# Local-attention transformer on Trainium2: the keys' squares stored with the two heads' halves exchanged

## Chip, cores and metric

The kernel runs on all 8 cores of one Trainium2 chip (two dies of four cores). Each core computes one quarter of one batch element's output; most of the stages are computed for the whole sequence of 1024 on each core. The time is the device time in microseconds of the slowest core.

## What is computed

The reference is a stack of eight layers over x of 2 x 1024 x 128 in float32, each applied to a layernorm of x and added back: a state-space layer, a windowed-attention transformer (`_L0_ffn_ref`, two layers deep), a causal single-head attention, the same transformer again, a rotary attention of 16 heads, a sign-weight linear layer, a causal attention of 16 heads with a relative bias, and the linear layer again. The change lies in the transformer. Cut to what matters there:

```python
def l2norm(t):
    return t / jnp.clip(jnp.linalg.norm(t, axis=-1, keepdims=True), 1e-12)

def _layer(x, wqkv, qs, ksc, wo, lg, lb, w1, b1, w2, b2):
    h = shift_token(x)
    q, k, v = jnp.split(h @ wqkv, 3, axis=-1)      # 8 heads of 64 features
    q = l2norm(q) * qs
    k = l2norm(k) * ksc
    q, k = rotary_xpos(q, k)
    x = x + local_attention(q, k, v) @ wo          # window 64, one window back
    ...                                            # layernorm, gated GELU feed-forward
```

## The kernel before

Features lie on the 128 partitions and tokens on the free axis. The eight heads are taken two at a time: a *pair* n is two heads (head 0 on partitions 0 to 63, head 1 on 64 to 127) for one group of 512 tokens. Four pairs make a *unit* (c = n % 4), four units a call of the stage (two layers times two token groups), and the stage is called twice: 32 pairs, 0 to 31, in 8 units. In PSUM, banks 0 and 1 (`PROJ`) hold a pair's projected queries (j = 0) and keys (j = 1), banks 2 and 3 (`NORM`) first the norms and then, in place, the scores; banks 4 to 7 are two rings for the rest.

For each pair:

1. `project` (line 882, TensorE): queries and keys, two matmuls of 128x128 by 512 columns.
2. `evacuate` (ScalarE): line 1045 copies both banks to `xs`, line 1047 writes their squares to `sq`. The queue of SyncE waits for the copy and moves the 32-row halves of `xs` to `xw` with four DMAs (`swap`, line 812) for the rotation.
3. `rotate_own` (line 1138, VectorE, waits for the copy and for the squares) multiplies the projections by the cosines; `rotate_swapped` multiplies `xw` by the sines (line 1146) and adds (line 1149).
4. `norm` (line 891, TensorE): the sum of squares over each head's 64 rows, by a matmul with 64x64 ones (`headw`), which leaves the sum on each of 64 partitions. Four matmuls of 64 rows by 64 columns over 512 columns, for j and head h.
5. `inverse_norm` (ScalarE): Ln (line 1053) and Exp (line 1055) in place.
6. `normalise` (line 1156, VectorE): the product of inverse norm and rotated values, into `qk`.
7. `scores` (TensorE): the mask goes in by two matmuls (line 899), then line 904 adds the scores in matmuls of 64 rows by 64 columns over 128 or 64 columns; head h reads rows h and writes bank `NORM + h`, and windows of even and odd number write the lower and the upper 64 partitions.
8. `exps` (line 1060, ScalarE), then `attend` (line 927), the division (lines 1163 and 1166, VectorE), `turn` (line 936) and its copy (line 1066).

Pair n + 1's norm is issued on TensorE right behind pair n's scores and waits for `exp_done` of pair n, since both use the `NORM` banks. Pair n + 2's projection follows behind `attend(n)`, and on ScalarE `evacuate(n + 2)` comes between `inverse_norm(n + 1)` and `exps(n + 1)`. At the last pair of a unit (c = 3) the next projection, evacuation and swap are issued late, because they need the tokens that the unit before wrote. From the second unit of a call on, the unit before's output projection (line 944, at c = 0 in the same iteration as the scores of that pair), residual and shift (lines 1172 to 1176, VectorE), centring (line 951), layernorm (lines 956, 1070, 1074, 1076, 1182, 1185), hidden matmuls (line 967), GELUs (line 1082, between two table loads), gatings (line 1191) and second feed-forward matmul (line 974) run in between. `gate_hidden` stands ahead of `rotate_swapped` on VectorE at c = 2. All queues are in program order, written out by hand in the `for n` loops of `pe`, `act`, `dve` and `sp`.

Of the kernel before, what the change touches and what calls it, by code (L numbers as in the profile page):

```python
# [15 lines left out]
ACT = mybir.ActivationFunctionType  # L16
# [31 lines left out]
DEPTH, HEADS, DH, WINDOW = 2, 8, 64, 64  # L48
# [37 lines left out]
def build(nc, ins, out):  # L86
    ctx = ExitStack()
    with ctx:
# [10 lines left out]
        def sb(name, shape, dt=F32):  # L99
            return ctx.enter_context(nc.sbuf_tensor(name, shape, dt))  # L100
# [12 lines left out]
        bank = [ps[:, i, :] for i in range(8)]  # L113
# [14 lines left out]
        headw = sb("headw", [P, DH])  # L128
# [581 lines left out]
        def need(eng, signal, count):  # L710

            if count > 0:
                eng.wait_ge(signal, count)
# [9 lines left out]
        class Transformer:  # L723
# [131 lines left out]
            def pe(self, pe, k):  # L855
# [30 lines left out]
                def norm(n):  # L886
                    pe.wait_ge(self.sq_done, n + 1)
                    need(pe, self.exp_done, n)
                    for j, h in ((0, 0), (1, 1), (1, 0), (0, 1)):
                        r = slice(h * DH, (h + 1) * DH)  # L890
                        mm = pe.matmul(bank[self.NORM + j][r, :], headw[r, :], sq[r, j, :], start=True, stop=True)  # L891
                    mm.then_inc(self.norm_ready, 1)

                def scores(n):
# [86 lines left out]
                first, last = k * PAIRS, (k + 1) * PAIRS - 1  # L981
                pe.wait_ge(ln_x.normed, ln_x.count(1 + 2 * k, NG - 1))
                project(first)
                values(first // CH, 0)
                values(first // CH, 1)
                norm(first)
                project(first + 1)
                for n in range(first, last + 1):
# [10 lines left out]
                    if near(n):  # L999
                        project(n + 1)  # L1000
                        attend(n)
                        values(u + 1, 0)
                        norm(n + 1)
                        values(u + 1, 1)
                        project(n + 2)
                        continue
                    if n < last:
                        norm(n + 1)
# [20 lines left out]
            def act(self, a, k):  # L1029
# [11 lines left out]
                def evacuate(n):  # L1041
                    x = ps[:, self.PROJ:self.PROJ + 2, :]
                    a.wait_ge(self.proj_ready, n + 1)
                    need(a, self.swapped, 64 * n)
                    a.activation(xs[:, :, :], x, ACT.Copy).then_inc(self.xs_done, 1)  # L1045
                    need(a, self.norm_ready, n)
                    a.activation(sq[:, :, :], x, ACT.Square).then_inc(self.sq_done, 1)  # L1047

                def inverse_norm(n):

# [35 lines left out]
                ln_x.act(a, 1 + 2 * k)  # L1086
                first, last = k * PAIRS, (k + 1) * PAIRS - 1
                evacuate(first)
                values(first // CH, 0)
                values(first // CH, 1)  # L1090
                inverse_norm(first)
                evacuate(first + 1)
                for n in range(first, last + 1):
                    u, c = divmod(n, CH)
                    tail = u % UNITS > 0
                    exps(n)
                    if n > first:
                        turned(n - 1)
                    if tail and c == 1:
                        square_centred(u - 1)  # L1100
                    if tail and c == 2:
                        gelus(u - 1)
                    if near(n):
                        evacuate(n + 1)
                        values(u + 1, 0)
                        inverse_norm(n + 1)
                        values(u + 1, 1)
                        evacuate(n + 2)
                        continue
                    if n < last:  # L1110
                        inverse_norm(n + 1)
                    if tail and c == 1:
                        inverse_deviation(u - 1)
                    if ahead(n):
                        evacuate(n + 2)
# [1195 lines left out]
```

## Time and profile before

| | before |
|---|---|
| median of 3 runs | 1189.53 us (1137.28 to 1224.39) |
| profiled execution | 1139.73 us |
| its span, slowest core (core 1) | 1138.0 us |
| spans of the eight cores | 1125.1 to 1138.0 us |
| granted TensorE clock of the cores | 0.935 to 0.945 of 2.4 GHz |
| TensorE busy | 966.3 us (85%) |
| VectorE busy | 611.7 us (54%) |
| ScalarE busy | 544.0 us (48%) |
| the two calls of the stage | about 184 to 366 and 453 to 640 us |

The span runs from the first to the last instruction of a core. A record of a matmul is one pass; a float32 matmul leaves two. Busy time of TensorE counts a stretch once however many matmuls are in flight. The profile puts idle time down to what ended it; idle time of an engine costs something only where the chain that ended last runs through it.

### The profile page before, as it was taken

What the parts mean: (1) busy time and instruction counts of PE and PEld (TensorE: products, weight loads), DVE (VectorE), ACT (ScalarE), POOL (GpSimd) and SP (SyncE); (2) the same over time, 40 slices, a digit from 0 to 9 for tenths busy, and PEclk for the clock granted to TensorE, in tenths of its full rate; (3) what the DMA queues carried; (4) which work ended last, traced back from release to release, by engine and by line L of the source; (5) the groups of instructions that cost most, each with busy time, mean ns of one, the idle gap of its engine ahead of it and who ended that gap; (6) DMA issues with size and microseconds to landing.
All of it is one profiled execution on the core that took longest, in us unless ns stands there. A gap on an engine that the chain in (4) does not pass through costs nothing. (4 is left out here: it accounts for less than half of the span.)

```text
span 1138.0 us, 14926 instructions; the slowest of 8 cores (1125.1 to 1138.0 us)
## 1 busy us (share of the span) xinstructions
PE 966.3 (85%) x5785; PEld 485.7 (43%) x5785; DVE 611.7 (54%) x901; ACT 544.0 (48%) x745; POOL 124.5 (11%) x101
## 2 busy tenths in 40 slices
PE   4669777799999767889999777999999985799996
PEld 2335442444444223344444333622222222488885
DVE  0576663565665232556565342988888605434241
ACT  2433214566656324656677321076666762345442
POOL 1045944000000130000000030000000005000000
PEclk8788977999999889899999888999999998799999
DMA  6200005132231000331323026500000002200000
GB/s 190 102 1 1 0 1 153 39 94 68 60 89 25 14 1 9 91 92 38 89 61 71 1 73 130 83 1 1 1 1 1 1 1 84 43 2 1 2 1 8
DMA packets 20888, 48.97 MB, mean 43 GB/s; under 512 B 5465, under 2 KB 12049, under 8 KB 19473
## 3 DMA queue, kind: packets, MB, share of 16 engines
q1 hardware_dynamic: 20818, 48.01, 17.4%
q8 instruction: 47, 0.77, 0.3%
q14 instruction: 23, 0.19, 0.1%
HBM read 21.46 MB, written 1.72 MB: 20 GB/s over the span
## 5 line engine op out<-in xcount | busy, mean ns | idle before, releaser
L2050 DVE TENSOR_REDUCE ra_mx<-ps 128x1 f32<-128x512 f32 x256 | 162.1, 686 | 47.3 <-PE ps L1893 47.3
L1995 ACT ACTIVATE ra_pt<-ps 128x1024 f32<-128x1024 f32 x128 | 123.7, 1022 | 42.9 <-PE ps L1910 42.8
L1893 PE MATMUL ps<-ra_ks,ra_qs 72*128 72x512 bf16 x256 | 90.7, 385 | 8.7 <-DMA ra_ks<-parts 7.9
L1910 PE MATMUL ps<-ra_qs,ra_ks 73*128 73x512 bf16 x256 | 75.6, 380 | 4.7 <-ACT ra_pt L1995 4.5
L891 PE MATMUL ps<-sq,headw 64*64 64x512 f32 x256 | 63.6, 615 | 9.3 <-ACT pt L1060 9.3
L882 PE MATMUL ps<-hA,wl 128*128 128x512 f32 x128 | 64.8, 629 | 6.7 <-DVE nT L203 6.4
L1138 DVE TENSOR_TENSOR ab<-ps,rot 128x1024 f32<-128x1024 f32 x32 | 39.2, 1225 | 57.1 <-ACT sq L1047 37.3
L1923 PE MATMUL ps<-ra_pt,ra_vc 128*32 128x512 f32 x512 | 68.2, 605 | 0.6 <-ACT ra_pt L1995 0.6
L1424 PE MATMUL ps<-cm_qm,cm_kk 128*128 128x32 f32 (+7 forms) x256 | 55.5, 327 | 4.0 <-DVE cm_bm L1653 4.0
L1146 DVE TENSOR_TENSOR ab<-xw,rot 128x1024 f32<-128x1024 f32 x32 | 39.2, 1224 | 36.2 <-DMA xw<-xs 36.1
L1060 ACT ACTIVATE pt<-ps 128x1024 f32<-128x1024 f32 x32 | 32.8, 1026 | 52.9 <-PE ps L904 52.9
L1053 ACT ACTIVATE ps<-ps,cols 128x1024 f32<-128x1024 f32 x32 | 34.8, 1088 | 45.9 <-PE ps L891 45.9
L1537 ACT ACTIVATE cm_pt<-ps 128x64 f32<-128x64 f32 (+3 forms) x64 | 26.2, 409 | 62.8 <-PE ps L1432 62.6
L1156 DVE SCALAR_TENSOR_TENSOR qk<-ps,ab 128x1024 f32<-128x1024 f32 x32 | 39.2, 1225 | 25.5 <-ACT ps L1055 23.8
L1893 PEld LDWEIGHTS ps<-ra_ks,ra_qs 72*128 72x128 bf16 x256 | 21.0, 97 | 71.7 <-DVE ra_mx L2050 36.0
L967 PE MATMUL ps<-xcf,wl 128*128 128x512 f32 x96 | 46.7, 640 | 5.7 <-DVE xcf L1185 5.7
L1448 PE MATMUL ps<-cm_pt,cm_vc 128*128 128x32 f32 (+7 forms) x256 | 50.5, 325 | 0.0
L1424 PEld LDWEIGHTS ps<-cm_qm,cm_kk 128*128 128x128 f32 x256 | 42.4, 195 | 11.9 <-issue 8.0
L1045 ACT ACTIVATE xs<-ps 128x1024 f32<-128x1024 f32 x32 | 32.8, 1024 | 30.1 <-PE ps L882 30.1
L1865 PE MATMUL ps<-ra_wo,ident 128*128 128x256 f32 (+1 forms) x132 | 46.6, 461 | 0.0
L514 ACT ACTIVATE m_ev<-ps 128x512 f32<-128x512 f32 x32 | 19.1, 597 | 57.5 <-PE ps L400 57.5
L927 PEld LDWEIGHTS ps<-vs,pt 128*64 128x64 f32 x512 | 32.8, 139 | 26.2 <-issue 26.2
(266 smaller groups left out, 1800.6 us busy)
## 6 DMA issues: line engine op xcount, KB each, us to landing
xw<-xs SPq DMA_DIRECT2D x128, 128.0 KB, 2.3
vs<-va SPq DMA_DIRECT2D x24, 260.0 KB, 3.2
rot<-in_rot SPq DMA_DIRECT2D x2, 2048.0 KB, 15.7
wl<-in_wl SPq DMA_DIRECT2D x2, 1606.5 KB, 16.5
ra_qs<-parts SPq DMA_DIRECT2D x12, 192.0 KB
vs<-va SPq DMA_DIRECT2D x12, 130.0 KB, 3.6
parts<-ra_pc SPq DMA_DIRECT2D x6, 256.0 KB, 2.2
cm_w<-in_cm_w SPq DMA_DIRECT2D x1, 1536.0 KB, 7.2
```

What stands on the lines that cost most here:

```text
L882: mm = pe.matmul(bank[self.PROJ + j], wl[:, self.layer(u), w:w + P], hA[:, self.layer(u), u % NG * GW:(u % NG + 1) * GW], start=True, stop ...
L891: mm = pe.matmul(bank[self.NORM + j][r, :], headw[r, :], sq[r, j, :], start=True, stop=True)
L967: mm = pe.matmul(bank[b + x], wl[:, self.layer(u), w:w + P], xcf[:, :], start=True, stop=True)
L1138: v.tensor_tensor(ab[:, 0, :, :], ps[:, self.PROJ:self.PROJ + 2, :], rotl[l][:, 0, :, g * GW:(g + 1) * GW], ALU.mult).then_inc(self.rot_do ...
L1424: mm = pe.matmul(bank[e % 2][:, c0:c0 + q1 - q0], self.kk[:, n % 2, h, j * P:(j + 1) * P], self.qm[:, n % 2, h, q0:q1], start=h == 0, stop ...
L1448: mm = pe.matmul(bank[4 + u % 2][:, self.head_cols(h, q0 - base, q1 - base)], self.vc[:, n % 2, j, h, :], self.pt[:, e % 3, h * self.qw:h ...
L1865: pe.matmul(bank[6][:, 0:width], ident[:, :], self.wo[:, :, :].rearrange("p u f -> p (u f)")[:, 0:width], start=True, stop=True)
L1893: pe.matmul(bank[b], self.qs[0:self.TERMS, u, h, q0:q0 + P], self.ks[0:self.TERMS, u, h, a * GW:(a + 1) * GW], start=True, stop=True)\
L1910: mm = pe.matmul(bank[h], self.ks[0:self.TERMS + 1, u, h, j * P:(j + 1) * P], self.qs[0:self.TERMS + 1, u, h, half * GW:(half + 1) * GW], ...
L1923: mm = pe.matmul(bank[6][32 * h:32 * h + 32, :], self.vc[:, u, j, h, :], self.pt[:, e % 4, h % 2, :], start=j == 0, stop=j == TB - 1, skip ...
L1995: a.activation(self.pt[:, e % 4, :, :], ps[:, 2 * pair:2 * pair + 2, :], ACT.Exp, scale=float(RD) ** -0.5)\
L2050: v.tensor_reduce(self.mx2[:, z % 2, k:k + 1], bank[self.at("row", r)], AX_X, ALU.max).then_inc(self.max_done, 1)
```

## The change

ScalarE writes the squares of the queries as before, in one instruction of half the columns, and those of the keys in two instructions, each with the 64 partitions of one head: head 0's squares go to partitions 64 to 127 of `sq[:, 1, :]` and head 1's to partitions 0 to 63. The norms' loop takes the four matmuls in the order (j, h) = (0,0), (0,1), (1,0), (1,1). For the keys (j = 1) the rows read are those of the other half, while the output still goes to the head's own partitions, so these two matmuls use the quadrants rows 64 to 127 by columns 0 to 63 and rows 0 to 63 by columns 64 to 127. The first two matmuls write the lower and upper half of bank 2, the last two those of bank 3. The weights (`headw`) are ones everywhere. The semaphores keep their counts.

```diff
@@ -886,9 +886,10 @@
                 def norm(n):
                     pe.wait_ge(self.sq_done, n + 1)
                     need(pe, self.exp_done, n)
-                    for j, h in ((0, 0), (1, 1), (1, 0), (0, 1)):
-                        r = slice(h * DH, (h + 1) * DH)
-                        mm = pe.matmul(bank[self.NORM + j][r, :], headw[r, :], sq[r, j, :], start=True, stop=True)
+                    for j, h in ((0, 0), (0, 1), (1, 0), (1, 1)):
+                        of = h ^ j
+                        r, to = slice(of * DH, (of + 1) * DH), slice(h * DH, (h + 1) * DH)
+                        mm = pe.matmul(bank[self.NORM + j][to, :], headw[r, :], sq[r, j, :], start=True, stop=True)
                     mm.then_inc(self.norm_ready, 1)
 
                 def scores(n):
@@ -1044,7 +1045,11 @@
                     need(a, self.swapped, 64 * n)
                     a.activation(xs[:, :, :], x, ACT.Copy).then_inc(self.xs_done, 1)
                     need(a, self.norm_ready, n)
-                    a.activation(sq[:, :, :], x, ACT.Square).then_inc(self.sq_done, 1)
+                    a.activation(sq[:, 0, :], x[:, 0, :], ACT.Square)
+                    for h in range(2):
+                        to = 1 - h
+                        last = a.activation(sq[to * DH:(to + 1) * DH, 1, :], x[h * DH:(h + 1) * DH, 1, :], ACT.Square)
+                    last.then_inc(self.sq_done, 1)
 
                 def inverse_norm(n):
 
```

## Rows read from the trace of the kernel before

**Rows 1.** the view of line 891: records, min/median/max ns; then who waited for it (us, times)

```profile
L891 PE MATMUL ps<-sq,headw x256: 589/589/1111, 190.0 to 627.4; 64*64 64x512 f32 x128
...
  ACT ps L1053: 45.9, 32
```

**Rows 2.** one core of the view of the cores

```profile
core 5: 1125.1 us, clock 0.945
```

**Rows 3.** the chain that ended last, unit of pairs 28 to 31: start us, us, what

```profile
592.25 2.31 DMA xw<-xs
...
595.85 1.24 DVE ab L1149
...
597.18 1.24 DVE qk L1156
...
601.37 1.93 PE ps L891 x8
...
612.66 1.89 PE ps L891 x8
...
626.12 1.86 PE ps L891 x8
```

**Rows 4.** Time line of TensorE, starts of bursts: start us, us, engine, line, tiles, shape, count

```profile
310.48 0.65 PE L891 MATMUL ps<-sq,headw 64*64 64x512 f32 x2
...
303.36 0.34 PE L904 MATMUL ps<-qk 64*64 64x128 f32 x4
...
303.36 1.09 PE L904 MATMUL ps<-qk 64*64 64x128 f32 x32
```

**Rows 5.** Windows, line 891 alone: stretch, its us, busy (count), weight loads, clock, DMA

```profile
466.00:469.70 3.70, 3.68 (x8) 0.83 (x8) 0.50 0.02 4
```

**Rows 6.** Groups of ScalarE by shape: count, busy us, mean ns, idle before and releaser

```profile
L1047 ACT ACTIVATE sq<-ps 128x1024 f32<-128x1024 f32 x32 | 32.6, 1018 | 0.0
...
L514 ACT ACTIVATE m_ev<-ps 128x512 f32<-128x512 f32 x32 | 19.1, 597 | 57.5 <-PE ps L400 57.5
L1513 ACT ACTIVATE cm_kk<-ps 64x512 f32<-64x512 f32 x32 | 18.9, 592 | 7.3 <-PE ps L1383 6.5
```

**Rows 7.** Time line of ScalarE, two neighbours of 128x512

```profile
62.28 1.08 ACT L471 ACTIVATE m_ea<-ps 128x512 f32<-128x512 f32 x2
```

**Rows 8.** Time line of ScalarE, unit of pairs 28 to 31; in brackets the idle time before

```profile
595.41 1.09 ACT L1055 ACTIVATE ps<-ps,cols 128x1024 f32<-128x1024 f32 x1
...
600.20 1.02 ACT L1060 ACTIVATE pt<-ps 128x1024 f32<-128x1024 f32 x1 [0.36 <-PE ps L904]
...
620.45 1.03 ACT L1060 ACTIVATE pt<-ps 128x1024 f32<-128x1024 f32 x1
...
623.28 1.86 ACT L1082 ACTIVATE gl<-ps,wl 128x512 f32<-128x512 f32 x3
```

**Rows 9.** Time line of VectorE, the same unit

```profile
608.37 1.23 DVE L1138 TENSOR_TENSOR ab<-ps,rot 128x1024 f32<-128x1024 f32 x1 [0.53 <-ACT sq L1047]
609.77 0.69 DVE L1172 TENSOR_TENSOR nT<-nT,ps 128x512 f32<-128x512 f32 x1 [0.18 <-PE ps L944]
...
610.94 0.43 DVE L1176 COPY hF<-nT 64x512 f32<-64x512 f32 x1
...
625.23 0.75 DVE L1191 SCALAR_TENSOR_TENSOR uh<-ps,wl,gl 128x512 f32<-128x512 f32 x1 [3.36 <-ACT gl L1082]
626.16 1.41 DVE L1191 SCALAR_TENSOR_TENSOR uh<-ps,wl,gl 128x512 f32<-128x512 f32 x2 [0.18 <-PE ps L967]
...
628.74 1.23 DVE L1149 TENSOR_TENSOR ab<-ab 128x1024 f32<-128x1024 f32 x1
630.28 1.22 DVE L1156 SCALAR_TENSOR_TENSOR qk<-ps,ab 128x1024 f32<-128x1024 f32 x1 [0.32 <-ACT ps L1055]
```

**Rows 10.** Time line of TensorE, the same unit

```profile
611.64 1.02 PE L951 MATMUL ps<-hF,centrew 128*128 128x512 f32 x2
...
631.68 0.59 PE L899 MATMUL ps<-maskb,identb 128*128 128x512 bf16 x2
```

## Prediction

> **What bounds the kernel now.** I read four views in this order.
>
> First what the trace says of one line, the norm matmuls (line 891): 256 records, two for each of the 128 matmuls, mostly 589 ns long, and ScalarE's first operation on their result (line 1053) waited 45.9 us for them in 32 pairs [rows 1]. That is 1.43 us a pair, so the end of a norm is something the kernel waits for.
>
> Second the cores: core 5 took 1125.1 us at a granted clock of 0.945 [rows 2] and the profiled core 1 took 1138.0 us, in the same execution. Some 13 us therefore come and go with the clock alone.
>
> Third the chain that ended last, over the last unit of four pairs (28 to 31). For pair 28 it runs through the swap of halves: a DMA of 2.31 us, the rotation and its sum on VectorE, then the product (line 1156) [rows 3]. The norm of pair 28 is not in it. The norms of pairs 29, 30 and 31 are, at 601.37, 612.66 and 626.12, each for 1.86 to 1.93 us [rows 3]. The stage is one long dependency: norm, Ln, Exp, product, scores, Exp, next norm, with TensorE's other work filling the gaps. This unit stands for six of the eight; the first unit of each call has no feed-forward beside it.
>
> Fourth the time lines of TensorE, ScalarE and VectorE in that unit, for the slack of everything that the edit touches.
>
> **The change, part by part.** *The norms.* A burst is eight records in 1.93 us [rows 3], and at its start only two are in flight [rows 4]. The head picks both the 64 rows that a matmul reads and the 64 columns that it writes, so four matmuls queue two deep on two quadrants. Each is two passes over 512 columns, so a quadrant does four passes one after the other. The last record is 0.59 us long [rows 1], so the starts of the four passes lie over 1.93 - 0.59 = 1.34 us: three steps of 0.43 us and 0.05 more in the first. The scores (line 904) do use four quadrants: four records are in flight at once, and 32 passes of up to 128 columns take 1.09 us [rows 4]. Two at a time, at the quarter of 0.43 (0.107 us) that 128 columns cost, 32 passes would need over 1.7 us; four at a time need 0.86 plus the last one's tail, which fits. Those four read different moving data in each quadrant, as the new norms do. So after the change each quadrant has two passes instead of four: 1.93 - 2 x 0.43 = 1.07, plus some 0.02 for two more matmuls issued in a row, 1.09 us. **The gain is 0.84 us per norm.** Where the clock is at its lower level, a burst is 3.68 us [rows 5] and the gain doubles; it is the only such one of 32.
>
> *The squares.* One 128x1024 Square of 1018 ns becomes one of 128x512 (597 ns by a copy of this shape, line 514) and two of 64x512 (592 ns: half the partitions save nothing) [rows 6]. Neighbours overlap: two of 128x512 take 1.08, so the second adds 0.49 [rows 7]. Three take 0.59 + 2 x 0.49 = 1.57 us, and **the last square ends 0.56 us later**. No row shows ScalarE writing another half than it reads. From below, the two halves could cost as little as one 128x512 (0.49), +0.06 in all; from above, no overlap at all gives +0.76. I take 0.56, as both shapes read the same. The instruction order and the DMAs do not change: xs is copied first, so the swap does not see the squares.
>
> *Who waits for the later squares.* Norms do not: a norm is issued one pair later, behind an Exp. Two others do: the Exp of the scores (line 1060), queued behind the squares on ScalarE, and rotate_own (line 1138) on VectorE, with everything behind it.
>
> Now one unit, by its four pairs.
> - Pair 28 (first of a unit). Its Exp of the norm ends at 595.41 + 1.09 = 596.50, but the sum on VectorE ends at 597.07 and the product starts at 597.18 [rows 3, 8]. The norm gains nothing here. But TensorE goes on to values and projection 29 by 0.84 earlier, so the copy, swap and sum of pair 29 are 0.84 earlier too. The Exp of the scores at 600.20 had 0.36 us of idle time before it [rows 8]; the squares ahead of it move by -0.84 + 0.56, hidden.
> - Pair 29. Its norm starts behind that Exp, unmoved, and ends 0.84 earlier. Both what its product waits for, the norm and the swap, are 0.84 earlier: gain 0.84. So are the projection and output matmuls on TensorE.
> - Pair 30. rotate_own at 608.37 starts only 0.84 - 0.56 = 0.28 earlier and ends at 609.32; the addition behind it (609.77) therefore moves by 0.44 instead of 0.84, and the copies end at 610.93 instead of 611.37 [rows 9]. The centring matmul that waits for them would like to start at 611.64 - 0.84 = 610.80 [rows 10] and gets its data near 611.0: 0.19 lost, since the norm follows on the same queue. The norm gives another 0.84. Sum so far 0.84 + 0.65 = 1.49.
> - Pair 31. The Exp at 620.45 has no idle time before it, so it moves by 1.49 - 0.56 = 0.93 only, and so do the table load and the GELUs at 623.28 behind it [rows 8]. VectorE's first gating moves from 625.23 to 624.30 and ends at 625.05, so the pair of gatings at 626.16 moves by 1.09 [rows 9]. TensorE's hidden matmuls, fed from VectorE, move by 1.49, the norm ends 2.3 earlier, and the rotation behind the gatings becomes the last to arrive. Its sum had 0.21 spare before the product at 630.28, and the mask matmul at 631.68 another 0.12 behind that product's end of 631.50 [rows 9, 10]. The unit therefore gains 1.09 + 0.21 + 0.12 = **1.42 us, not 4 x 0.84 = 3.36**.
>
> The two units without a feed-forward beside them: pair 0 gains 0.68 (VectorE's sum had that much spare), pair 1 0.84, pair 2 nothing, as its swap is last, and pair 3 0.63 through its earlier projection, since the Exp behind the squares gives back 0.2: 2.1 us.
>
> **The sum:** 6 x 1.42 + 2 x 2.1 = 12.7 us. Against the profiled execution's own 1139.73 us this gives 1127.0 us, 1.1% less. That execution is near the lowest of the three runs shown (1137.28) and far below their median of 1189.53; I predict on the level of the profiled one.
>
> One rule speaks against the change. In the new order the head-0 and head-1 matmuls of the queries read different rows and write different halves of the same bank, next to one another; before, neighbours wrote different banks. The scores' row groups write different banks too, so [rows 4] do not settle it. The Trainium skill (PSUM — Partial Sum Buffer, "PSUM bank collisions raise a hardware error") quotes that different row tiles may not access one bank at the same time and that software must keep them apart, and reports the error as measured for the same bank and the same quarter of the partitions. By the strict reading the norms would lose their overlap (the third rival below), by the narrow one nothing changes; these are different halves of the partitions, and I take the narrow one.
>
> **The rivals.**
> - *Two at a time as before.* The bank or the shared rows let only two quadrants stream. Then a burst stays at 1.93 and the squares' 0.56 is all that is left. In a unit, rotate_own delays the centring by 0.2, the GELUs are 0.76 late, the gatings 0.6, less 0.21 spare: 0.4, and the Exp of the first pair 0.1 to 0.2 behind its 0.36 idle. Some 0.5 in 8 units is +4: 1144 us. For it: no row shows this bank pattern. Against it: the four records in flight [rows 4].
> - *Every norm pays in full.* 32 x 0.84 = 27 us, 1113 us. For it: norms are in the chain in three pairs of four [rows 3]. Against it: the sum's 0.11 us before pair 28's product and the gatings.
> - *One bank, one row group at a time, with issue in order.* The second matmul waits for the first, the third runs beside the second, the fourth waits for both: six passes instead of four, +0.86 us a norm. Pairs 29 to 31 pay it in full and pair 28 0.18 (its spare is 0.68): 2.8, with the squares' 0.5 3.3 a unit, 8 units: +26, 1166 us, slower. It decides from a burst that is 0.7 us longer than before. Eight passes in a row would give 1.7 a norm, some +50. For it: the order of the new loop. Against it: the partitions are disjoint.
>
> **How the numbers follow.** I give my forecast 0.68, two at a time 0.14, every norm in full 0.08 and the serial bank 0.10. My own case spans 1118 to 1138: the squares' bounds move it by -3 and +3, the clock of the slowest core by some 6 either way. The range of 1112 to 1148 takes in the first and second rival and leaves out the third. A measurement of this kernel can tell about 2%, or 23 us, from no change: below 1117 is faster, above 1162 slower. Faster has 0.07 of the second rival and 0.03 of my own case's edge, slower the serial bank's 0.10, and 0.80 is left for no difference.
>
> **What would show it.** Right: four records of line 891 in flight at the start of a burst, a burst of 1.09 us, line 1053's idle time down from 45.9 to about 20 us; three squares in 1.57 us; the product of a unit's first pair still behind VectorE's sum; the last product of a unit behind the gatings. Wrong: two in flight, or one; a Square of much over 592 ns that writes the other half; a stage that gains 3 us a unit; a lower granted clock in the stage, which a denser TensorE could bring.

## The result and the profile after

The changed kernel takes 0.9951 of the time of the kernel before, with a 95% interval of 0.9929 to 0.9972: 5.6 us faster (3.2 to 8.1). Medians of 19 runs each are 1133.15 us (1129.59 to 1205.76) and 1139.14 us (1135.56 to 1232.61); disturbed runs are left out of the ratio, and they are why the median of the first three runs of before lay at 1189.53. The profiled execution took 1132.36 us, with spans of 1119.5 to 1130.6 us. I had forecast 1127.0, inside 1112 to 1148. The sign and the range held; the size did not: less than half of the 12.7 us that I had worked out. The range would have held the time of no change at all as well.

The norms did what they were meant to. This is what the trace of the changed kernel says of their line (892 now; lines behind line 1051 move by 5), on core 5, the slowest:

```profile
L892 PE MATMUL ps<-sq,headw x256: 589/611/1112, 180.0 to 618.8; 64*64 64x512 f32 x128
  issue: 28.3, 24
  ACT pt L1065: 16.4, 12
  ACT sq L1051: 6.1, 8
who waited for it (us, times):
  ACT ps L1058: 17.4, 24
```

ScalarE's Ln waited 45.9 us for the norms [rows 1] and waits 17.4 now (15.6 on core 1). New is a third line, on which the norms themselves wait for the squares (6.1 us, 8 times). The time line of TensorE on core 1 shows the burst of pair 28 as it starts, and what stands around it:

```profile
584.87 0.66 PE L892 MATMUL ps<-sq,headw 64*64 64x512 f32 x4
```

```profile
582.96 1.98 PE L870 MATMUL ps<-wl,hA 128*128 128x512 f32 x4
584.87 1.09 PE L892 MATMUL ps<-sq,headw 64*64 64x512 f32 x8
586.91 1.99 PE L870 MATMUL ps<-wl,hA 128*128 128x512 f32 x4 [0.94 <-DVE otok L1171]
588.73 1.88 PE L882 MATMUL ps<-hA,wl 128*128 128x512 f32 x4
```

Four records are in flight where there were two [rows 4], and the burst lasts 1.09 us instead of 1.93 [rows 3]. But ahead of the matmul behind it, `values(u + 1, 1)` (line 870), TensorE then stands idle for 0.94 us, and what it waits for is the division of the attention's output on VectorE. In the kernel before (core 1) this division, line 1166, was over at 593.50, and the matmul started at 594.17, on the norm's end:

```profile
592.81 0.69 DVE L1166 TENSOR_TENSOR otok<-ps,rden 128x512 f32<-128x512 f32 x1
...
592.30 1.93 PE L891 MATMUL ps<-sq,headw 64*64 64x512 f32 x8
594.17 1.99 PE L870 MATMUL ps<-wl,hA 128*128 128x512 f32 x4
```

The idle time of line 870 that was put down to this was 4.9 us (6 times) before, on core 1; it is 16.6 us here (core 5; the same on core 1):

```profile
L870 PE MATMUL ps<-wl,hA x64: 591/592/697, 176.5 to 588.1; 128*128 128x512 f32 x64
  DVE otok L1171: 16.6, 12
```

The squares on ScalarE (core 1), with the copy ahead of them and what follows:

```profile
590.64 1.02 ACT L1046 ACTIVATE xs<-ps 128x1024 f32<-128x1024 f32 x1 [0.64 <-PE ps L882]
591.57 0.59 ACT L1048 ACTIVATE sq<-ps 128x512 f32<-128x512 f32 x1
592.17 1.19 ACT L1051 ACTIVATE sq<-ps 64x512 f32<-64x512 f32 x2
593.39 1.02 ACT L1065 ACTIVATE pt<-ps 128x1024 f32<-128x1024 f32 x1
```

They last from 591.57 to 593.36, 1.79 us, against 1.02 for the one of before [rows 6]: 0.78 later, not 0.56. The Exp of the scores of pair 28 had 0.36 us of idle time before it [rows 8]; now it has none. It also starts 2.75 us behind the start of the copy. In the kernel before, an Exp that followed the square directly started 1.83 us behind it (core 1):

```profile
618.62 1.03 ACT L1045 ACTIVATE xs<-ps 128x1024 f32<-128x1024 f32 x1 [0.57 <-PE ps L882]
...
620.45 1.03 ACT L1060 ACTIVATE pt<-ps 128x1024 f32<-128x1024 f32 x1
```

So such an Exp comes 0.92 us later, and not 0.78: before, it overlapped the end of the square by 0.11 us, and it does not overlap the last of the three (0.02 us behind its end). The cost of the squares is also seen on the page's row of rotate_own, before and then changed:

```profile
L1138 DVE TENSOR_TENSOR ab<-ps,rot 128x1024 f32<-128x1024 f32 x32 | 39.2, 1225 | 57.1 <-ACT sq L1047 37.3
L1143 DVE TENSOR_TENSOR ab<-ps,rot 128x1024 f32<-128x1024 f32 x32 | 39.2, 1225 | 79.3 <-ACT sq L1051 55.4
```

**A sharper measure.** The whole program's time carries several us of the clock from one execution to the next. A unit of the stage does not: from the copy of one unit's first pair to that of the next, the units that have a feed-forward beside them give the same time on all cores. Of before, this distance is 46.52 to 46.61 us in 32 readings (the four such units that another unit of the call follows, on eight cores); of after it is 46.30 to 46.34. On core 1 of the changed kernel the two ends of one reading are these rows of ScalarE's time line, 581.98 - 535.66 = 46.32:

```profile
535.66 1.02 ACT L1046 ACTIVATE xs<-ps 128x1024 f32<-128x1024 f32 x1 [1.18 <-PE ps L882]
...
581.98 1.02 ACT L1046 ACTIVATE xs<-ps 128x1024 f32<-128x1024 f32 x1 [1.21 <-PE ps L882]
```

So a unit gained 0.26 us where I had forecast 1.42. I read all experiments by this number, worked out in the same way from each run's trace (median of the 32 readings), beside the ratio. The 32 readings of a run lie within 0.21 us of each other, but for e7, whose unit of pairs 4 to 7 takes 47.12 to 47.16 on all cores; GpSimd has four scalings of a table more to do there. The two first units of the calls are not in it.

### The profile page after: what moved, and what is told of

Read it like the earlier page. It is cut to its first block and busy times, and to the rows that moved or that the text cites. A ratio compares the mean times of both kernels' runs of the same rounds, so it can differ in the third digit from the quotient of the medians.

```text
span 1130.6 us, 14990 instructions; the slowest of 8 cores (1119.5 to 1130.6 us)
## 1 busy us (share of the span) xinstructions
PE 942.5 (83%) x5785; PEld 476.0 (42%) x5785; DVE 609.8 (54%) x901; ACT 569.7 (50%) x809; POOL 124.6 (11%) x101
## 5 line engine op out<-in xcount | busy, mean ns | idle before, releaser
L892 PE MATMUL ps<-sq,headw 64*64 64x512 f32 x256 | 36.6, 643 | 16.4 <-ACT pt L1065 16.4
L192 ACT ACTIVATE lns<-ps 128x512 f32<-128x512 f32 (+1 forms) x15 | 8.7, 583 | 72.5 <-PE ps L184 72.5
```

## Experiments

| kernel | norms | squares | unit, us | ratio (95%) |
|---|---|---|---|---|
| before | two quadrants | one, ScalarE | 46.58 | 1 |
| changed | four | three, exchanged | 46.32 | 0.9951 (0.9929 to 0.9972) |
| e1 | four | one | 44.70 | 0.9852 (0.9837 to 0.9867) |
| e2 | two | three, own places | 47.56 | 1.0050 (1.0034 to 1.0066) |
| e3 | four | three, exchanged; output first | 45.71 | 0.9933 (0.9919 to 0.9947) |
| e4 | two | one; output first | 46.58 | 0.9993 (0.9981 to 1.0005) |
| e5 | four | three, from xs | 45.48 | 0.9898 (0.9809 to 0.9987) |
| e6 | four | queries ScalarE, keys GpSimd | 44.70 | 0.9841 (0.9752 to 0.9930) |
| e7 | two | queries ScalarE, keys GpSimd | 46.58 | 0.9943 (0.9868 to 1.0018) |
| e8 | two | three, full height | 46.58 | none |
| e9 | four | one, ScalarE's queue 0.76 us longer | 45.15 | none |
| e10, e12 | four | as e6, again | 44.72, 44.71 | 0.9896 (0.9789 to 1.0004), 0.9769 (0.9631 to 0.9907) |
| e11 | two | three, own places, upper first | 47.81 | none |

From e5 on, the runs of the kernel before scattered more (1136.6 to 1255 us), hence the wide intervals; the unit's time did not scatter.

**e1: the new norms with one Square.** In the changed kernel; it leaves out the exchange of the keys' halves, as e9 does:

```diff
-                    a.activation(sq[:, 0, :], x[:, 0, :], ACT.Square)
-                    for h in range(2):
-                        to = 1 - h
-                        last = a.activation(sq[to * DH:(to + 1) * DH, 1, :], x[h * DH:(h + 1) * DH, 1, :], ACT.Square)
-                    last.then_inc(self.sq_done, 1)
+                    a.activation(sq[:, :, :], x, ACT.Square).then_inc(self.sq_done, 1)
```

> The changed kernel with one 128x1024 Square per pair, in place of three instructions; the norms' loop stays the new one. It leaves out the exchange of the keys' halves, so each key head is divided by the other head's norm. My theory (A): four quadrants at once give 0.84 us a norm, and what the squares add after the copy (0.78 us in the changed kernel's trace) sends most of it back, because rotate_own, output (line 1171) and the ring for values(u+1, 1) are queued behind them. Without the longer squares a unit gains about 0.6 at its first pair, 0.84 at its second, 0.84 at its third and 0.2 to 0.3 at its last, less 0.4 of overlaps: 1.8 us, six units, and 2.2 in each first unit: 15 us, ratio 0.987 to the kernel before. Rival (B): the norms lie beside other work in most pairs and the squares cost nothing; then this is as the changed kernel, 0.995. Rival (C): the granted clock falls as TensorE has less to do; then this has the lowest clock of all and no more than 0.995.

Measured: 44.70 us a unit, 1.88 less than before, and a ratio of 0.9852, 16.8 us. The norms alone are worth three times what the change brought. Rival B falls: they are not hidden, and the squares cost. Rival C falls too: the cores' clock was 0.933 to 0.944, as before's 0.935 to 0.945. The wait at line 870 is down to 7.3 us on core 1.

**e2: the squares alone.** In the kernel before:

```diff
-                    a.activation(sq[:, :, :], x, ACT.Square).then_inc(self.sq_done, 1)
+                    a.activation(sq[:, 0, :], x[:, 0, :], ACT.Square)
+                    for h in range(2):
+                        to = h
+                        last = a.activation(sq[to * DH:(to + 1) * DH, 1, :], x[h * DH:(h + 1) * DH, 1, :], ACT.Square)
+                    last.then_inc(self.sq_done, 1)
```

> The kernel before with the squares in three instructions (one of 128x512, two of 64x512), each written to the partitions that it reads; the norms as before, two quadrants. (A): the squares alone cost: rotate_own and all behind it 0.78 us later, values(u+1, 1) 0.2, the Exp of the scores of a unit's first pair 0.6, the GELUs 0.8. About 1.0 to 1.5 us a unit: 8 to 12 us, ratio 1.007 to 1.010. (B): 1.000 to 1.002. It also settles whether the lost overlap between neighbouring squares comes from writing the other half: if so, two of 64x512 take about 1.08 us here, and the price is halved; if it comes from the shape, they take 1.20 as in the changed kernel.

Measured: 47.56 us a unit, 0.98 more, just under the 1.0 to 1.5 that A gave, and a ratio of 1.0050. B, under 1.002, falls. On the question of the overlap neither answer is the whole one. The time line of ScalarE on core 5:

```profile
594.34 0.59 ACT L1047 ACTIVATE sq<-ps 128x512 f32<-128x512 f32 x1
594.82 1.19 ACT L1050 ACTIVATE sq<-ps 64x512 f32<-64x512 f32 x2
```

The first narrow square starts 0.48 us after the wide one, but the two narrow ones take 1.19 together, no overlap. In the changed kernel the first one, too, starts 0.60 behind. This led to e8 and e11.

**e3 and e4: the output ahead of rotate_own.** At the last pair of a unit, in the changed kernel (e3) and in the kernel before (e4):

```diff
                     if near(n):
-                        rotate_own(n + 1)
                         output(n)
+                        rotate_own(n + 1)
```

> The changed kernel with output(n) ahead of rotate_own(n + 1) on VectorE at the last pair of a unit, so that values(u+1, 1) no longer waits behind the squares. (A): that matmul waited 0.94 us for output in the changed kernel's trace; up to 1.0 us in six units: 5 to 6 us less than the changed kernel, ratio 0.990 to the kernel before. ScalarE may give some of it back, as the Exp of the scores of the next pair has no idle time left before it. (B): what comes last in a unit is not this, and it is as the changed kernel, 0.995.

> The kernel before with the same exchange of output(n) and rotate_own(n + 1). (A): there output ended 0.6 us before TensorE came to values(u+1, 1), so nothing: 1.000, within 0.001. If it gains 3 us or more, the order is worth it without the change, and the third run says less of it.

Measured: e3 45.71 us a unit, 0.61 less than the changed kernel, and 0.9933; e4 46.58, nothing. So the order costs nothing before and 0.6 us a unit with the change. Of the 1.0 us that A allowed, the rest was given back: the copy of pair 29 comes 1.02 us earlier than in the changed kernel (counted from the copy of pair 28), but the Exp of the scores of pair 28 only 0.61, since it then waits for the scores again. The time lines of core 1, TensorE and ScalarE:

```profile
579.63 1.09 PE L892 MATMUL ps<-sq,headw 64*64 64x512 f32 x8
580.65 1.98 PE L870 MATMUL ps<-wl,hA 128*128 128x512 f32 x4
582.47 1.88 PE L882 MATMUL ps<-hA,wl 128*128 128x512 f32 x4
585.80 0.60 PE L900 MATMUL ps<-maskb,identb 128*128 128x512 bf16 x2 [1.45 <-DVE qk L1161]
```

```profile
581.91 1.09 ACT L1060 ACTIVATE ps<-ps,cols 128x1024 f32<-128x1024 f32 x1
582.92 1.02 ACT L1039 ACTIVATE va<-ps 128x1024 f32<-128x1024 f32 x1
584.39 1.02 ACT L1046 ACTIVATE xs<-ps 128x1024 f32<-128x1024 f32 x1 [0.45 <-PE ps L882]
```

Line 870 follows the norm without a gap, and the copy of the next pair starts 0.45 us after ScalarE is free, about as in the kernel before. What is still missing against e1 is 1.01 us a unit.

**e5: no one on VectorE waits for the squares.** In the changed kernel:

```diff
-                    a.activation(sq[:, 0, :], x[:, 0, :], ACT.Square)
+                    a.wait_ge(self.xs_done, n + 1)
+                    a.activation(sq[:, 0, :], xs[:, 0, :], ACT.Square)
...
-                        last = a.activation(sq[to * DH:(to + 1) * DH, 1, :], x[h * DH:(h + 1) * DH, 1, :], ACT.Square)
+                        last = a.activation(sq[to * DH:(to + 1) * DH, 1, :], xs[h * DH:(h + 1) * DH, 1, :], ACT.Square)
...
                     v.wait_ge(self.xs_done, n + 1)
-                    v.wait_ge(self.sq_done, n + 1)
```

> The changed kernel with the three squares read from xs in SBUF instead of from PSUM, so that rotate_own needs to wait for the copy alone and no longer for the squares. ScalarE keeps the same three squares and 0.1 to 0.2 us more for the wait for its own copy. A unit took 46.58 us before, 46.32 changed, 45.72 with the output first, 44.70 with one square. My theory (A): what is left between 45.72 and 44.70 is ScalarE's own queue (the Exp of the scores and the GELUs behind the squares), which this does not touch: 45.6 to 46.0 us a unit, ratio 0.993, no better than the run with the output first. Rival (D): the rest is also rotate_own and the additions behind it on VectorE, at the other pairs: 44.9 to 45.3 us a unit, ratio 0.988.

Measured: 45.48 us a unit, 0.84 less than the changed kernel, between the two: under A's 45.6 to 46.0 and over D's 44.9 to 45.3. The ratio, 0.9898 with its wide interval, doesn't tell them apart. The squares read from SBUF take 628 to 636 ns instead of 589 to 599 and wait for their own copy; they end 3.03 us behind the start of the copy instead of 2.72, and an Exp directly behind them starts 0.19 us later than in the changed kernel. So the true share of the wait on VectorE is larger than 0.84.

**e9: ScalarE's queue alone.** In e1, one more instruction of about the length of the difference, behind the signal (`spare` is a tile of its own, 128x800):

```diff
                     a.activation(sq[:, :, :], x, ACT.Square).then_inc(self.sq_done, 1)
+                    a.activation(spare[:, :], wl[:, 0, 0:800], ACT.Copy)
```

> The run with one whole Square per pair and the new norms' loop (its unit took 44.70 us), with one more ScalarE instruction of 128x800 behind the squares' signal, from weights into a spare tile: some 0.77 us more in ScalarE's queue, while rotate_own and the norm get the squares as early as with one square. It leaves out the exchange of the halves, and what it adds is not used. Theory (A), in two shares: of the 1.62 us that the three squares cost a unit, 0.85 went when VectorE no longer waited for them, so the other 0.77 is ScalarE's queue, and a unit takes 45.3 to 45.6 us here, ratio 0.990 to 0.992. Rival (E): the shares do not add up, since either wait covers the other: then the queue alone costs nearly nothing (44.7 to 44.9), or nearly all (46.0 and more).

Measured: 45.15 us a unit, 0.45 more than e1. It is under A's 45.3 to 45.6 and over E's low case. So both waits cost by themselves, 0.84 and 0.45 of the 1.62 us. Whether the other 0.33 appears only when both are there is not shown, since neither run stands exactly for its share. An Exp directly behind the added instruction starts 2.58 us behind the copy's start, against 2.74 in the changed kernel and 1.82 with one square, so 0.16 us of ScalarE's wait is missing here; and e5 has 0.19 us more of it than the changed kernel. Both make the sum too small. There is no ratio of its own.

**e6 and e7: the keys' squares on GpSimd.** In the changed kernel (e6; e7 is the same in the kernel before with one multiply of 128x512 in its own place; the new semaphore `sqk_done` and the four scalings that move are left out of the cut):

```diff
+                for n in range(k * PAIRS, (k + 1) * PAIRS):
+                    p.wait_ge(self.xs_done, n + 1)
+                    need(p, self.norm_ready, n)
+                    for h in range(2):
+                        to = 1 - h
+                        s = xs[h * DH:(h + 1) * DH, 1, :]
+                        p.tensor_tensor(sq[to * DH:(to + 1) * DH, 1, :], s, s, ALU.mult).then_inc(self.sqk_done, 1)
+                        p.wait_ge(self.sqk_done, 2 * n + h + 1)
...
+                    pe.wait_ge(self.sqk_done, 2 * (n + 1))
...
+                    need(a, self.sqk_done, 2 * n)
...
-                    a.activation(sq[:, 0, :], x[:, 0, :], ACT.Square)
-                    for h in range(2):
...
-                    last.then_inc(self.sq_done, 1)
+                    a.activation(sq[:, 0, :], x[:, 0, :], ACT.Square).then_inc(self.sq_done, 1)
```

> The changed kernel with the keys' squares on GpSimd: two multiplies of 64x512 from xs, each into the other half, one waiting for the other; ScalarE does one 128x512 Square. The four scalings of the second rotation table move behind the squares of pairs 4 to 7. (A): ScalarE's queue is 0.43 us shorter than with one whole square, so a unit takes 44.3 to 44.7 us and the ratio is 0.981 to 0.985, if a multiply takes up to 1 us: at the first pair of a unit the norm starts 1.9 us after the copy. Each 0.5 us more of both multiplies costs that norm 0.5 us, which the 0.8 us of room before its product takes up. If VectorE is slowed by GpSimd's reads of SBUF (its products longer than 1225 ns), it is the slower for it. (D): as e5: what counts is rotate_own, which here waits for one short square: 44.9 or less as well, so this run tells the two apart less than the run before.

> The kernel before (two quadrants) with the keys' squares on GpSimd, one multiply of 128x512 in its own place, and the same move of the four scalings. (A): the shorter queue of ScalarE is worth little while the norms are long: 46.3 to 46.6 us a unit, ratio 0.996 to 1.000. The difference to the run with four quadrants on GpSimd should then be 1.9 us a unit, as between the kernel before and the run with one square (46.58 to 44.70).

Measured: e6 44.70 us a unit and e7 46.58, each the same to 0.01 us as its partner with one whole Square (e1 and before). The difference of 1.88 us is the same, too. So the norms' gain is the full one in a kernel that computes everything, and ScalarE's shorter queue adds nothing beyond one Square; my lower end of 44.3 was not reached. The time line of the start of a unit on core 1 shows why the slower engine does no harm:

```profile
570.14 1.03 ACT L1056 ACTIVATE xs<-ps 128x1024 f32<-128x1024 f32 x1 [1.21 <-PE ps L890]
...
571.30 2.15 POOL L853 TENSOR_TENSOR sq<-xs 64x512 f32<-64x512 f32 x2 [15.04 <-ACT xs L1056]
571.75 1.22 DVE L1149 TENSOR_TENSOR ab<-ps,rot 128x1024 f32<-128x1024 f32 x1 [3.68 <-ACT xs L1056]
...
573.55 1.09 PE L901 MATMUL ps<-sq,headw 64*64 64x512 f32 x8 [0.45 <-issue]
```

GpSimd is done at 573.45, and the norm starts at 573.55, 0.45 us after TensorE was free for it; VectorE's rotation at the same time lasts its usual 1.22.

**e10 and e12: e6 again.** The same kernel without an edit.

> The same kernel as the one with the four quadrants and the keys' squares on GpSimd, again, for a narrower interval: its unit took 44.70 us like that of the run with one square, whose ratio was 0.985, so 0.984 to 0.986 by theory (A).

> The kernel with four quadrants and the keys' squares on GpSimd once more, as its two intervals so far (0.975 to 0.993 and 0.979 to 1.000) are too wide for what its trace says. Its two stages took 343.4 us in both traces, 15 us less than before. Theory (A): 0.984 to 0.988. If the kernel gives the 15 us back elsewhere (a lower clock in the stages behind, say) it is 0.990 or more.

Measured: 44.72 and 44.71 us a unit again. The ratios of 0.9896 and 0.9769 have intervals of 1% and more either way, and do not narrow the first (0.9841, 0.9752 to 0.9930). That e6 beats the kernel before is shown by two of three intervals; that it beats the changed kernel rests on the units, 44.70 against 46.32, and on e1, its partner in the trace.

**e8 and e11: what loses the overlap of two squares.** In the kernel before, three squares that all span 128 partitions (e8), and e2 with the upper half first (e11):

```diff
-                    a.activation(sq[:, :, :], x, ACT.Square).then_inc(self.sq_done, 1)
+                    a.activation(sq[:, 0, :], x[:, 0, :], ACT.Square)
+                    a.activation(sq[:, 1, 0:256], x[:, 1, 0:256], ACT.Square)
+                    a.activation(sq[:, 1, 256:512], x[:, 1, 256:512], ACT.Square).then_inc(self.sq_done, 1)
```

```diff
-                    for h in range(2):
+                    for h in (1, 0):
                         to = h
```

> The kernel before with the squares in three instructions that all span 128 partitions: 128x512, 128x256, 128x256. Same elements for ScalarE as one instruction. If an instruction overlaps its neighbour wherever both start at the same partition, the three end 0.1 to 0.15 us later than the one (each start 0.06 us dearer), and a unit takes 46.6 to 46.7 us, ratio 1.000 to 1.001. If three instructions cost what they do in the changed kernel (0.6 us from start to start, no overlap), the squares end 0.3 us or more later and a unit takes 46.9 or more, ratio 1.002 to 1.003.

> The kernel before with the split squares in their own places (as the second run), the upper half first. There the 64x512 behind the 128x512 started 0.48 us after it and the next one 0.60; with the halves exchanged both started 0.61 behind. If neighbours overlap where they start at the same partition, both distances are about 0.60 here, since the first now goes from partition 0 to 64 and the second back, and the squares end as late as in the changed kernel. If it is the second narrow one that is always later, they stay 0.48 and 0.60.

Time lines of ScalarE on core 1, e8 and then e11:

```profile
590.14 0.59 ACT L1047 ACTIVATE sq<-ps 128x512 f32<-128x512 f32 x1
590.61 0.39 ACT L1048 ACTIVATE sq<-ps 128x256 f32<-128x256 f32 x1
590.88 0.41 ACT L1049 ACTIVATE sq<-ps 128x256 f32<-128x256 f32 x1
```

```profile
587.65 0.59 ACT L1047 ACTIVATE sq<-ps 128x512 f32<-128x512 f32 x1
588.25 1.20 ACT L1050 ACTIVATE sq<-ps 64x512 f32<-64x512 f32 x2
```

In e8 each starts before its neighbour ends (0.47 after a record of 0.59, 0.27 after one of 0.39), the squares end 0.13 us later than one would, and a unit stays at 46.58. In e11 none of the three overlaps another, and a unit takes 47.81, 0.25 more than e2 for the 0.13 us by which the squares end later still. Both came out as the start partition has it: squares that start at the same partition as the one ahead overlap it, those that start at another do not. The Exp agrees: directly behind the last square it overlaps by 0.10 us in e11, where that square is the lower half, and starts 0.02 us after its end in e2, where it is the upper.

e11 also has the last square end exactly as late as in the changed kernel, with the old norms, and so completes a square of four, but for the Exp behind it, which comes 0.12 us earlier than there: 46.58 and 47.81 with two quadrants, 44.70 and 46.32 with four. The norms are worth 1.88 us a unit beside one square and 1.49 beside three; the three squares cost 1.23 with long norms and 1.62 with short ones.

## Why the prediction had the sign and not the size

- **The norms, 0.84 us each: right**, to the hundredth. A burst is 1.09 us, with four in flight. The strict rule on banks would have made a rival true and did not: the matmuls that read the lower 64 rows and those that read the upper 64 write different halves of one bank at once here. That is the Trainium skill's narrow reading (PSUM — Partial Sum Buffer, "PSUM bank collisions raise a hardware error"), by which only a shared quarter of the partitions collides; the trace agrees as far as these halves go. The rivals "two at a time" and "one bank, one row group at a time" are out by the same rows. What the first of them put down for the squares alone, 0.5 us a unit, was too low in the same way: e2 has 0.98 and e11 1.23.
- **The squares, 0.56 us: mis-sized.** The last ends 0.78 later, which is what rotate_own sees, and an Exp directly behind it starts 0.92 later. I took the overlap of two instructions that both start at partition 0 [rows 7] for a pair that does not. My upper bound, without any overlap among the three, was 0.76; it had no term for the Exp's own overlap.
- **"But TensorE goes on to values and projection 29 by 0.84 earlier": the step that failed.** It goes on 0.17 us later than before, since the second piece of `values` (`values(u + 1, 1)`) takes its banks from the ring, and the piece ahead of it there is the output of pair 27, the last of the unit before, which VectorE divides only behind rotate_own of pair 28, and that waits for the squares of pair 28. In the kernel before it had about 0.6 us of room (593.50 to 594.17). Both ends moved against each other: the norm's by 0.84 to the front, the division by 0.78 to the back. I had named rotate_own and "everything behind it" as waiting, and then followed it only at pair 30. With the step gone, pair 29's swap, its product and ScalarE's squares were late as well.
- **ScalarE at the first pair, "hidden": wrong by consequence.** The squares ahead of the Exp of pair 28 moved by +0.17 + 0.78 instead of -0.84 + 0.56, against 0.36 us of idle time, so that Exp and the norm behind it came 0.6 late. The norm's 0.84 covers that, and 0.2 more.
- **Pairs 30 and 31: the mechanism was right.** The centring waits for the copies behind rotate_own, the GELUs behind the squares set the gatings, and in the changed kernel the three gatings run in one go behind the GELUs, where the last two had waited for TensorE [rows 9] (VectorE's time line, core 1):

```profile
618.02 2.07 DVE L1196 SCALAR_TENSOR_TENSOR uh<-ps,wl,gl 128x512 f32<-128x512 f32 x3 [3.48 <-ACT gl L1087]
```

  With 0.78 for rotate_own and 0.92 for the Exp in the place of 0.56, my own sum gives 0.84, then 0.84 - 0.43 for the centring, so 1.25; then 1.25 - 0.92 = 0.33 at the GELUs, 0.33 + 0.16 at the gatings and 0.49 + 0.21 + 0.12 = 0.82 us a unit. e3, in which the failed step is mended, has 0.38 at the GELUs, 0.66 at the last two gatings, 0.87 at the last product and 0.87 a unit (core 1, counted from the copy of pair 28). So of the 1.16 us by which I was out per unit, 0.55 (1.42 to 0.87) is the size of the squares and 0.61 (0.87 to 0.26) the missed wait.
- **The rival "every norm pays in full"**, 3.36 us a unit, is out: even without any longer square, e1 gives 1.88, since VectorE's sum and the gatings stand right ahead of the product at two pairs in four.
- **The two first units, 2.1 us each: not borne out.** From the copy of pair 0 to that of pair 4 the median of the eight cores is 41.48 us before and 41.75 after, in the second call 42.56 and 42.86. They are no steady measure, as one of their norms can fall into the lower level of the clock. In the second call it did so on all cores before (3.68 us for the burst, a mean granted clock of 0.88 over the unit, 42.55 to 42.58 us), and on five after (1.98 to 1.99 us, 0.84, 42.86 to 42.87 us); the other three, at 0.89 to 0.93, took 38.47 to 40.11. So 4.2 of the 12.7 us of my sum stand on a term that the traces do not show, and why the clock was low for longer there was not traced.
- **The whole kernel.** Six units of 0.26 to 0.42 (the last unit of a call counted to its last Exp) make 1.9 us. The two calls together, each from its first copy to the end of its last Exp, took 360.5 us before and 358.6 after (medians of the cores), and the time fell by 5.6, 3.2 at the low end. Outside them the cores' median was 771.4 us in the profile before, 767.5 after and 771.6 in e1, but also 766.3 in e4, whose ratio is 0.9993; so one profiled execution cannot say where the rest lies. The part beyond 2 us was not traced to a cause, and stays open. The sign of a unit rests on what two larger effects left over, 1.88 us gained and 1.62 lost, and my sum had sized that remainder more than five times too large: that the sign held owes something to luck.

## What to carry to other kernels

Where one engine's work is made shorter at the price of another's, follow both ends of every wait between them, as each takes its part of the same room: here 0.84 us earlier and 0.78 us later met in a slack of 0.6. The place to look is each queue behind the lengthened instruction, down to the buffers that its later entries free, and not only who reads the result. The price was not in the idea: put on an engine that has nothing to do (e6), the same exchange leaves the full 1.88 us a unit.

## What the runs showed of the hardware

- Two neighbouring ScalarE instructions that read PSUM overlap by 0.10 to 0.13 us where both start at the same partition (0.48 us from start to start for a record of 0.59) and not at all (0.60) where the start moves between partition 0 and 64. That was seen where only the writing moves (the first narrow square of the changed kernel), where both move (e2, e11), and where only the reading moves back (the Exp behind the last square of the changed kernel, 0.02 us behind its end though its scores had been ready for 0.7 us). Where the squares read `xs` in SBUF instead (e5), that last case overlapped by 0.09 us; why is open. The Trainium skill (ScalarE: Activation LUTs, "What ACT_TABLE_LOAD costs") gives about 93 ns of overlap for neighbours; the trace comes near it in the first case, and the second is an exception to it. Writing another half than is read costs next to nothing by itself: a median of 593 ns against 588 in place (e2).
- Four 64x64 quadrants of TensorE run at once with four matmuls of 512 columns, also where matmuls that read different halves of the rows write the two halves of one bank: 1.09 us for eight records, against 1.93 on two quadrants.
- GpSimd takes 1.04 us to multiply 512 columns, over 64 partitions (1036 ns, e6) as over 128 (1039 ns, e7), so two halves cost twice as much as the whole.
